# Layer 3 of a pair network in blocks of four steps instead of two, in a fused attention and mixture-of-experts kernel

## The diff under test

Before, `layer3` was called after layer 2 of every even step (for the first group, after step 5), once each. Now it is called twice in a row, after steps 6, 10, ... 30 of a batch for its groups 0 to 13 and after step 2 of the next batch for groups 14 and 15. The calls behind the last batch's loop, the rings and all waits stay as they were.

```diff
@@ -947,12 +947,12 @@
                 if n == STEPS:
 
                     pe.wait_ge(route_done, 1)
-                if s == L3_BEHIND + 1:
-                    layer3(b, 0)
-                elif s % 2 == 0 and s > L3_BEHIND:
+                if s % 4 == 2 and s > L3_BEHIND:
+                    layer3(b, (s - L3_BEHIND) // 2 - 1)
                     layer3(b, (s - L3_BEHIND) // 2)
-                elif s % 2 == 0 and s < L3_BEHIND and b:
-                    layer3(b - 1, GROUPS + (s - L3_BEHIND) // 2)
+                elif s == 2 and b:
+                    layer3(b - 1, GROUPS - 2)
+                    layer3(b - 1, GROUPS - 1)
```

## The program it belongs to

```python
h = jnp.einsum('bsd,fd->bsf', xn, W1)
pair = jax.nn.relu(h[:, :, None, :] - h[:, None, :, :] + b1)      # 128 features of a pair
pair = jax.nn.relu(jnp.einsum('bijf,gf->bijg', pair, W2) + b2)    # layer 2: 128 -> 64
sim = jnp.einsum('bijg,og->bijo', pair, W3)[..., 0] + b3[0]       # layer 3: 64 -> 1
diag = jnp.arange(S)
sim = sim.at[:, diag, diag].set(0.0)
k_sparse = max(1, int(S * SPARSITY))                              # 25 of 256
_, top_idx = jax.lax.top_k(sim, k_sparse)
```

## Baseline

| | us |
|---|---|
| median of 3 runs | 1759.93 (1753.12 to 1771.72) |
| the profiled execution | 1758.91, span 1757.2 |
| TensorE (PE) busy | 1651.1 (94%) |
| VectorE (DVE) busy | 1553.3 (88%) |
| ScalarE (ACT) busy | 1405.5 (80%) |
| GpSimd (POOL) busy | 1032.7 (59%) |
| L920, layer 2: busy, idle before it | 972.7, 67.3 |
| L932, layer 3: busy, idle before it | 275.8, 1.1 |
| L1148, second relu: busy, idle before it | 568.6, 141.8 |
| L1111, first relu on ScalarE: busy, idle before it | 656.4, 0.6 |
| L1346, first relu on VectorE: busy, idle before it | 805.3, 81.3 |

### Its profile

One profiled execution on the slowest core, in us unless ns is written; L12 is line 12 of the kernel. 1 busy time (PEld: TensorE's weight loads), 2 busy tenths in 40 slices (PEclk: granted clock), 3 DMA queues, 4 the chain that ended last, 5 costly groups with the idle time before them and its releaser, 6 DMA issues.

```text
span 1757.2 us, 30003 instructions
## 1 busy us (share of the span) xinstructions
PE 1651.1 (94%) x9012; PEld 718.8 (41%) x9012; DVE 1553.3 (88%) x4410; ACT 1405.5 (80%) x2580; POOL 1032.7 (59%) x1009
## 2 busy tenths in 40 slices
PE   7979999999999999999999999999999999999998
PEld 6722222222222222222222222222222599988887
DVE  6888879999999999999999999999899678957888
ACT  5679878899998988899989889989799777934342
POOL 3307766666666666666666666666666534465556
PEclk9999999999999999999999999999999999999999
DMA  5723111111111111111111111111131266532333
GB/s 187 254 75 113 61 50 41 50 44 49 44 51 47 44 49 44 50 42 51 44 48 44 50 47 44 47 44 38 44 94 37 72 205 210 174 125 71 116 120 109
DMA packets 80281, 137.38 MB, mean 78 GB/s; under 512 B 22161, under 2 KB 46609, under 8 KB 80145
## 3 DMA queue, kind: packets, MB, share of 16 engines
q0 software_dynamic: 31744, 69.27, 14.2%
q1 hardware_dynamic: 48400, 66.43, 11.4%
HBM read 95.76 MB, written 39.85 MB: 77 GB/s over the span
## 4 chain that ended last, share of the span: by engine, by line
ACT 44%; PE 37%; DVE 4%; another core or an unknown queue 3%; issue 3%; DMA 1%; SPq 1%; POOL 0%; POOLq 0%; DVEq 0%; ACTq 0%
ACT arena L1111 23%; PE ps L920 20%; ACT arena L1148 19%; PE ps L960 10%; PE ps L932 5%; DMA arena<-slot_inputs 1%; ACT ps L1153 1%; PE ps L980 1%; DVE arena L1346 1%; PE ps L1010 0%; DVE hTs_low L1717 0%; DVE xTe_low L1626 0%; DMA arena<-xn_rows 0%; DVE arena L1735 0%
## 5 line engine op out<-in xcount | busy, mean ns | idle before, releaser
L754 POOL DMA_INDIRECT arena<-kv_rows,gidx x800 | 807.1, 1009 | 512.4 <-issue 228.5
L920 PE MATMUL ps<-arena,w2t 128*64 128x512 f32 x4096 | 972.7, 602 | 67.3 <-ACT arena L1148 49.0
L1346 DVE TENSOR_SCALAR arena<-arena 128x256 f32<-128x256 f32 x2592 | 805.3, 374 | 81.3 <-PE ps L920 41.5
L1148 ACT ACTIVATE arena<-ps,b 128x1024 f32<-128x1024 f32 x512 | 568.6, 1111 | 141.8 <-PE ps L920 88.7
L1111 ACT ACTIVATE arena<-arena 128x256 f32<-128x256 f32 x1504 | 656.4, 510 | 0.6 <-PE ps L884 0.6
L920 PEld LDWEIGHTS ps<-arena,w2t 128*64 128x64 f32 x4096 | 284.7, 136 | 747.6 <-issue 707.6
L932 PE MATMUL ps<-arena,w3win 128*32 128x512 f32 x2048 | 275.8, 606 | 1.1 <-issue 0.8
L932 PEld LDWEIGHTS ps<-arena,w3win 128*32 128x32 f32 x2048 | 40.9, 108 | 211.0 <-issue 168.4
L830 POOL DMA_INDIRECT arena<-slot_outputs,slot_get x64 | 69.2, 1081 | 29.3 <-issue 16.2
L1260 ACT ACTIVATE off_diag<-ps 128x512 f32<-128x512 f32 (+1 forms) x24 | 14.3, 596 | 78.7 <-remote 34.2
L706 POOL DMA_INDIRECT slot_inputs<-arena,slot_put x40 | 41.9, 1046 | 59.4 <-issue 51.4
(11 more groups left out here) (162 smaller groups left out, 1928.4 us busy)
## 6 DMA issues: line engine op xcount, KB each, us to landing
arena<-kv_rows,gidx POOLq DMA_INDIRECT x800
slot_inputs<-arena SPq DMA_DIRECT2D x16, 640.0 KB, 3.9
arena<-slot_inputs SPq DMA_DIRECT2D x40, 256.0 KB
slot_outputs<-arena SPq DMA_DIRECT2D x40, 256.0 KB
arena<-in_L_attn_x_dram SPq DMA_DIRECT2D x16, 256.0 KB, 3.0
xn_rows<-arena SPq DMA_DIRECT2D x16, 256.0 KB, 3.9
arena<-in_L_attn_x_dram SPq DMA_DIRECT2D x8, 512.0 KB
arena<-xn_rows SPq DMA_DIRECT2D x8, 512.0 KB
```

Of the source, the lines that this page charges most:

```text
L754: pool.indirect_dma_start(out=kvg[:, h, r, :], out_offset=None, in_=kv_dram, in_offset=bass.IndirectOffsetOnAxis(ap=gidx[:, h, r:r + 1], a ...
L920: last = nc.tensor.matmul(ps_l2(n)[v * G2:(v + 1) * G2, u, :], w2t[:, :], r1[:, n % R1, 4 * u + 2 * v:4 * u + 2 * v + 2, :], start=True, s ...
L1148: nc.scalar.activation(r2[:, n % R2, :].rearrange("p (u n) -> p u n", u=2), ps_l2(n), ACT.Relu, bias=b2[:, 0:1]).then_inc(r2_done, 1)
L1346: row = nc.vector.tensor_scalar(r1[:, (b * BSTEPS + s) % R1, k, :], h_rows(b, 0), h_rows(b, 1)[:, at:at + 1], 0.0, ALU.add, ALU.max)
```

## On the chip

Change in run time: +0.99%.

The changed kernel takes 1776.27 us (median of 14 runs, 1770.24 to 1802.30) against 1758.82 us for the kernel before in the same comparison: a ratio of 1.0099, 95% interval 1.0068 to 1.0130. It is slower by 1%, about 17 us, where 1743 us were forecast.

A forecast was written before the change was run, and what follows sets the result against it. The prediction took ScalarE and TensorE to bound the pair stage in turns. From overlapping savings of 13 us (fewer layer changes) and 27 us (moved block), allowing for VectorE, it took 17 us: 1743 us, range 1716 to 1775.

The forecast's parts named there:

- ScalarE and TensorE take turns in setting the end, so only 34% of TensorE's saving counts: Pair stage: of 38 us less TensorE work over 512 steps, only the chain's 34% counts, 13 us.
- The prediction's further term: Pair stage: moving a block out of TensorE's part of the chain leaves 0.85 us saved per sixteen steps, 27 us.
- each change between the layers costs 0.15 us, so 0.30 us are saved in four steps: TensorE, layers 2 and 3: four steps fall from 9.16 to 8.86 us, 38 us less TensorE work over 512 steps.
- the block that moves out costs nothing: Pair stage: the layer 3 block moved out of TensorE's chain part falls where ScalarE sets the pace, at no cost.
- The prediction's way to slower: Doubled block holds TensorE 1.9 us ahead of step 15, for which ScalarE waits: 26 us more, 1786 us; slower chance 0.20.

## Looking back

### Why the prediction was wrong

**Main cause.** The change saved TensorE work as meant, but TensorE then stood idle for longer than it had saved. In batches 1 to 14 of sixteen its idle time is 47.3 us more and its busy time 25.5 us less, so this part took 21.7 us more (1146.9 us instead of 1125.2 us). In gaps of over 0.25 us before layer 2, it grew by 37.7 us before the steps that now are the fourth of layer 2 in a row (69.6 us, 31.9 us before) and by 27.5 us (27.9 us, 0.4 us before) nearly all before the step at which VectorE takes the similarities of the batch before; before the other steps it fell by 16.8 us.

**The first part: runs of four on a ring of three.** With layer 3 collected into blocks for four steps, the steps of layer 2 come four in a row, but layer 2's results have a PSUM ring of three places, which ScalarE's second relu empties. Three steps without layer 3 in between take 3 x 1.72 = 5.2 us. The place of the first of them comes free, in the median, 6.85 us after its layer 2 began (start of layer 2 to end of the second relu, in the trace of the kernel before). With layer 3 after every second step those three steps hold one or two blocks of 1.0 us, work that TensorE can do while it waits: 6.2 to 7.2 us, about the 6.85 us needed. Without it TensorE stands before the fourth step. With the blocks moved two steps, the stops left the steps where they had been and 47.2 us of 94.6 us stood before steps 0, 4, 8 and 12 (37 us at fourth steps in a row), and the kernel took 1788.24 us; another 25.8 us stood earlier in a run, which this account does not explain. That a run longer than the ring costs the time is read from the traces and from where the stops moved and is not shown by an experiment of its own: no run had a ring of four, since the eight PSUM banks are taken.

**The second part: the last layer 3 of a batch.** It ends later within its step, since two groups stand together behind step 2, and VectorE takes its result, the similarities, at step 5. Before, VectorE came 0.44 us after its recorded end and never waited in batches 2 to 13. After the change it came in most batches within 0.4 us of the end and waited up to 5.4 us in seven batches of the stage; in five of them TensorE then stopped for 4.1 to 4.5 us and ran at least 3.4 us at half clock. With VectorE reading a fixed part of SBUF there, without the wait, in both kernels, the changed one took 1768.89 us and the one before 1757.84 us: the other 11 us remain without this wait. That the wait itself is worth the 6 us left of the 17 is not clear of the noise. Doubling the last two groups alone, with all others single, cost as much as the whole change (1781.86 us, ratio 1.0117, interval 1.0074 to 1.0161), though it has one run of four in a batch instead of eight. Putting them back alone, with all others doubled, left the kernel at 1773.37 us (ratio 1.0079, interval 1.0032 to 1.0125). So neither part is the whole, and how the 17 us divide between them is open.

**The half clock, for which the prediction had no term.** With every stop of TensorE of over 2.5 us in the changed kernel's pair stage came a stretch at half clock: nine, 34.1 us in all, against two and 6.8 us before. As an estimate from the busy time in them, in batches 1 to 14, the same work took 14 us longer for it. This is a cost of the stops, inside the sum above, and eats a good third of what the change saved.

**The step "ScalarE and TensorE take turns in setting the end, so only 34% of TensorE's saving counts" failed.** The chain of waits gave ScalarE 64% of a stretch, and the prediction read this as ScalarE's work setting the pace, with spare time for a shifted block. With ScalarE's work cut by 18% (727.8 us busy in 1000 us instead of 891.7 us) and VectorE's by 12%, the kernel before took 1755.63 us, the same as without the cut (ratio 0.9987, interval 0.9963 to 1.0010). A chain through a full engine in a ring of three buffers is not a proof that the engine's work is the limit. The prediction's further term, 0.85 us less in every sixteen steps because a block leaves the chain, came out the other way: sixteen steps take 41.0 us on average instead of 40.2 us.

**What sets the pace is, as far as the runs show, TensorE together with signals that come late.** By the records layer 2 or 3 ends, and the engines that wait for it are released up to 5.5 us later, in single cases more, several of them in the same moment: in the changed kernel layer 3 ended at 678.62 us, VectorE and ScalarE went on at 683.81 and 683.90 us. With ScalarE's work cut in the kernel before, it stood waiting before 125 of 444 second relus, and these began a median 4.4 us after the recorded end of their layer 2. With its full work it waited before 57 of 448, 51 of them until over 3 us after that end, and went to the others straight from other work, so both its work and the late signals are in the 6.85 us above; with the work cut they were 6.1 us. What holds the signals is not shown by any trace or run here, nor how much of the delay is an end of a matmul that the profile models too early. The Trainium skill ("TensorE: Matmul & The Clock Gate", section "The cost: per-tile semaphore tail") puts the delay of one increment on the last of some packed matmuls at well under 0.2 us; the delays measured here are more than an order of magnitude beyond it, and the measurement decides.

**The step "each change between the layers costs 0.15 us, so 0.30 us are saved in four steps" held.** By the shortest distances between starts of steps in the traces, four steps with two single blocks take 2 x (2.81 + 1.74) = 9.10 us and with one doubled block 3.67 + 1.76 + 1.72 + 1.72 = 8.87 us; by slightly longer and more frequent ones they take 2 x (2.86 + 1.77) = 9.26 us and 3.72 + 1.77 + 1.72 + 1.72 = 8.93 us. That is 0.23 to 0.33 us, or 29 to 42 us in the kernel, where the prediction had 38 us. TensorE's busy time fell by 33.0 us, in spite of the half clock. The Trainium skill ("TensorEngine Tiling (Array Packing)", "Key Properties") says that a change of tiling mode drains the engine; that agrees with the smaller busy time of the longer blocks.

**The step "the block that moves out costs nothing" failed** for the reason given as the first part: it was not seen that the single blocks were useful work inside a wait.

**The warning was there.** The prediction's way to slower was a doubled block that delays a step for which ScalarE waits, with 1786 us and a chance of 0.20. The sign was right and the size near (26 us, measured 17 us), and the mechanism was close but not the same: the block delays the end of the batch's layer 3, which VectorE needs, and its absence elsewhere leaves TensorE nothing to do. The row on which that warning rested, ScalarE idle 108.3 us of 1000 us although the chain passes through it, should have had more weight: an engine that sets the pace does not stand for 4.04 us in every sixteen steps.

### What to carry to other kernels

When blocks of a second kind of work are collected between runs of a first, compare the longest run with the depth of the ring that the first kind fills: small blocks in between may be what fills the time until a buffer comes free. Before lengthening the distance between a result and its reader, look how much time the reader has behind it; 0.44 us was all there was here. And a chain of waits through an engine does not make its work the limit: take work away from that engine and look, before a sum is built on the chain's shares. When TensorE gets new stops, count what it runs at half clock behind them too.

### What the runs showed of the hardware that was not expected

- Signals of finished matmuls reached waiting engines up to 5.5 us after the recorded (modelled) end, in single cases later, in bunches, in every kernel of this study. In the kernel before, ScalarE stood for about 4.0 us in nearly every sixteen steps for a layer 2 whose record had ended 0.7 us before ScalarE began to wait (the wait at 706.52 us behind the first of the two steps at 699.85 us):

```profile
699.85 3.65 PE L920 MATMUL ps<-arena,w2t 128*64 128x512 f32 x16
...
706.52 1.12 ACT L1148 ACTIVATE arena<-ps,b 128x1024 f32<-128x1024 f32 x1 [4.04 <-PE ps L920]
```

- Cutting ScalarE's busy time by 164 us and VectorE's by 116 us per 1000 us left the time as it was (ratio 0.9987, interval 0.9963 to 1.0010).
- A stop of 4.1 us of TensorE was followed by 3.4 us at half clock, in which a step of layer 2 took 3.6 us instead of 1.94 us. The Trainium skill ("TensorE: Matmul & The Clock Gate", part on the clock gate) describes such a fall of the clock after idling; the trace agrees, with a granted clock of 0.50 in 686.40 to 689.80 us.
